# Rotary attention: first head's query and key columns loaded and split alone, tables in halves, other heads split inside the first unit

### What does this kernel compute?

```python
q = jnp.einsum('btm,mhd->bthd', x, w_aq)      # B, T, M, H, D = 2, 1024, 128, 8, 128
k = jnp.einsum('btm,mhd->bthd', x, w_ak)
v = jnp.einsum('btm,mhd->bthd', x, w_av)
q = _rope(q)                                  # halves of a head turned by cos and sin tables
k = _rope(k)
s = jnp.einsum('bihd,bjhd->bhij', q, k) / D_HEAD
s = s - jnp.asarray(INF_APPROX, x.dtype) * mask     # causal
p = jax.nn.softmax(s, axis=-1)
o = jnp.einsum('bhij,bjhd->bihd', p, v)
r = jnp.einsum('bihd,hdm->bim', o, w_ao)
```

### What does the change do?

The loads come in another order: one chunk of x, the first head's 128 columns of the query and key weights, the second chunk, the first halves of both tables, their other halves and the masks, chunks 2 and 3, the value and output weights, and the other seven heads' columns last. The chunks of x are turned one by one within the attention's own order, each in a bank of its own, chunks 2 and 3 after the first four projections. The other heads' 896 columns are split by ACT in steps 0 and 1 and by DVE in steps 4 and 6 of the first unit; the experts' loads and the clearing wait for that (`w_dve` 6 in place of 2). The masks and the copy of x into the accumulator move within GpSimd's order.

```diff
     def sync(sp):
-        sp.dma_start(w32[:, 0, :], wq_d).then_inc(w_loaded, 16)
-        sp.dma_start(w32[:, 1, :], wk_d).then_inc(w_loaded, 16)
+        inp.load(sp, 0)
+        sp.dma_start(w32[:, 0, 0:128], wq_d[:, 0:128]).then_inc(w_loaded, 16)
+        sp.dma_start(w32[:, 1, 0:128], wk_d[:, 0:128]).then_inc(w_loaded, 16)
+        inp.load(sp, 1)
         k.load_tables(sp)
+        inp.load(sp, 2)
+        inp.load(sp, 3)
         sp.dma_start(w32[:, 2, :], wv_d).then_inc(wvo_loaded, 16)
...
-        sp.wait_ge(w_dve, 2)
+        sp.dma_start(w32[:, 0, 128:], wq_d[:, 128:]).then_inc(rest_loaded, 16)
+        sp.dma_start(w32[:, 1, 128:], wk_d[:, 128:]).then_inc(rest_loaded, 16)
+        sp.wait_ge(w_dve, 6)
         early.load(sp, 0, w32)
...
     def load_tables(sp):
-        sp.dma_start(k.cos[:, :], c_cos).then_inc(k.tables, 16)
-        sp.dma_start(k.sin[:, :], c_sin).then_inc(k.tables, 16)
+        sp.dma_start(k.cos[:, 0:512], c_cos[:, 0:512]).then_inc(k.tables, 16)
+        sp.dma_start(k.sin[:, 0:512], c_sin[:, 0:512]).then_inc(k.tables, 16)
+        sp.dma_start(k.cos[:, 512:T], c_cos[:, 512:T]).then_inc(k.late_tables, 16)
+        sp.dma_start(k.sin[:, 512:T], c_sin[:, 512:T]).then_inc(k.late_tables, 16)
+        sp.dma_start(k.tri[:, :, :], c_tri).then_inc(k.late_tables, 16)
...
# PE
-        pe.wait_ge(k.made, k.MADE)
-        pe.wait_ge(set_up, 1)
-        x_ready(pe)
+        pe.wait_ge(k.loaded, 16)
+        inp.turn(pe, 0)
+        inp.turn(pe, 1)
         pe.wait_ge(w_dve, 2)
         for n in ROPED:
+            inp.chunk_ready(pe, PIECES[n][1])
             project(0, 0, n, FIRST[n])
+        inp.turn(pe, 2)
+        inp.turn(pe, 3)
+        inp.chunk_ready(pe, NCH - 1)
         fold()
...
+        pe.wait_ge(k.made, k.MADE)
+        pe.wait_ge(set_up, 1)
         unit(0, 0, first=True)
+        pe.wait_ge(w_dve, 6)
         unit(0, 1)
...
# ACT
+        def first_head():
+            inp.upper(act, 0)
             act.wait_ge(w_loaded, 32)
             for side in range(2):
-                nc.scalar.activation(w16[:, side, 0, :], w32[:, side, :], ACT.Copy, scale=WS).then_inc(w_act, 1)
+                nc.scalar.activation(w16[:, side, 0, 0:128], w32[:, side, 0:128], ACT.Copy, scale=WS).then_inc(w_act, 1)
+            inp.upper(act, 1)
+            inp.upper(act, 2)
+            inp.upper(act, 3)
+            upper(0, 0, ROPED[0])
             for half in range(2):
                 act.wait_ge(w_pe, 1 + half)
...
+        def other_heads(side):
+            act.wait_ge(rest_loaded, 32)
+            nc.scalar.activation(w16[:, side, 0, 128:], w32[:, side, 128:], ACT.Copy, scale=WS).then_inc(w_act, 1)
...
                 next_pieces(upper, h, b, i - 1, last_unit)
+                if first and i < 2:
+                    other_heads(i)
...
# DVE
+        def first_head():
+            inp.lower(dve, 0)
             dve.wait_ge(w_loaded, 32)
             for side in range(2):
+                lower_weights(side, 0, 128, 1 + side)
+            inp.lower(dve, 1)
+            k.tables_ready(dve, 0)
             piece(0, 0, ROPED[0], FIRST[ROPED[0]])
             piece(0, 0, ROPED[1], FIRST[ROPED[1]])
+            inp.lower(dve, 2)
+            inp.lower(dve, 3)
+            k.tables_ready(dve, 1)
+            piece(0, 0, ROPED[2], FIRST[ROPED[2]])
+            piece(0, 0, ROPED[3], FIRST[ROPED[3]])
             for half in range(2):
                 dve.wait_ge(w_act, 5 + half)
...
+        def other_heads(side):
+            dve.wait_ge(rest_loaded, 32)
+            lower_weights(side, 128, H * 128, 7 + side)
...
                 next_pieces(piece, h, b, i, last_unit)
+                if first and i in (4, 6):
+                    other_heads((i - 4) // 2)
...
# GpSimd
-        for c in range(NCH):
-            x_loaded(pool, c)
-        nc.gpsimd.tensor_copy(acc[:, :, :], x[:, :, :]).then_inc(set_up, 1)
+        k.set_masks(pool)
...
         pieces(0, 0)
+        for c in range(NCH):
+            x_loaded(pool, c)
+        nc.gpsimd.tensor_copy(acc[:, :, :], x[:, :, :]).then_inc(set_up, 1)
         early.set_zero(pool)
```

More of the change, by code:

```diff
@@ L102, in constants @@
     k.ln_sems = [sem("ln_" + w) for w in ("var_done", "pool_chain", "rstd_done", "x_done", "transposed", "xT_done")]
-    k.loaded, k.tables = sem("consts_loaded"), sem("tables_loaded")
+    k.loaded, k.tables, k.late_tables = sem("consts_loaded"), sem("tables_loaded"), sem("late_tables_loaded")
     k.params = sem("params_loaded")
@@ L112, in sync, with tables_ready @@
         sp.dma_start(k.ident[:, :], c_ident).then_inc(k.loaded, 16)
-        sp.dma_start(k.tri[:, :, :], c_tri).then_inc(k.loaded, 16)
     def load_tables(sp):
-        sp.dma_start(k.cos[:, :], c_cos).then_inc(k.tables, 16)
-        sp.dma_start(k.sin[:, :], c_sin).then_inc(k.tables, 16)
+        sp.dma_start(k.cos[:, 0:512], c_cos[:, 0:512]).then_inc(k.tables, 16)
[3 more added lines that the diff above has]
+        sp.dma_start(k.tri[:, :, :], c_tri).then_inc(k.late_tables, 16)
+    def tables_ready(eng, half):
+        if half == 0:
+            eng.wait_ge(k.tables, 32)
+        else:
+            eng.wait_ge(k.late_tables, 48)
+    k.tables_ready = tables_ready
     def gpsimd(pool):
@@ L122, in gpsimd, with set_masks @@
         nc.gpsimd.memset(k.half[:, :], -0.5).then_inc(k.made, 1)
-        pool.wait_ge(k.loaded, 32)
+        pool.wait_ge(k.loaded, 16)
+        nc.gpsimd.tensor_copy(k.ident16[:, :], k.ident[:, :]).then_inc(k.made, 1)
+        nc.gpsimd.tensor_copy(k.identh[:, :], k.ident[:, :]).then_inc(k.made, 1)
+    def set_masks(pool):
+        tables_ready(pool, 1)
         nc.gpsimd.tensor_scalar(k.negmask[:, :], k.tri[:, 1, :], -1e30, None, ALU.mult).then_inc(k.made, 1)
         nc.gpsimd.tensor_copy(k.lower16[:, :], k.tri[:, 1, :]).then_inc(k.made, 1)
-        nc.gpsimd.tensor_copy(k.ident16[:, :], k.ident[:, :]).then_inc(k.made, 1)
-        nc.gpsimd.tensor_copy(k.identh[:, :], k.ident[:, :]).then_inc(k.made, 1)
+    k.set_masks = set_masks
     def keep_awake(count, bank):
@@ L320, in early_weights, with rotary_attention @@
     return s
-def rotary_attention(nc, sb, sem, k, x, x16, acc, wq_d, wk_d, wv_d, wo_d, x_loaded, x_ready, early, banks):
+def rotary_attention(nc, sb, sem, k, x, x16, acc, wq_d, wk_d, wv_d, wo_d, x_loaded, inp, early, banks):
     s = Stage()
@@ L362, in rotary_attention @@
     w_loaded = sem("a0_w_loaded")
+    rest_loaded = sem("a0_w_rest_loaded")
     w_act = sem("a0_w_act")
@@ L575, in value @@
                                  ACT.Copy).then_inc(prj_act, 1)
-        def split_weights():
+        def first_head():
+            inp.upper(act, 0)
             act.wait_ge(w_loaded, 32)
             for side in range(2):
-                nc.scalar.activation(w16[:, side, 0, :], w32[:, side, :], ACT.Copy, scale=WS).then_inc(w_act, 1)
+                nc.scalar.activation(w16[:, side, 0, 0:128], w32[:, side, 0:128], ACT.Copy, scale=WS).then_inc(w_act, 1)
[3 more added lines that the diff above has]
+            upper(0, 0, ROPED[0])
             for half in range(2):
@@ L583, in split_weights @@
                 nc.scalar.activation(wvT[:, 512 * half:512 * half + 512], S[half], ACT.Copy).then_inc(w_act, 1)
-            upper(0, 0, ROPED[0])
+            upper(0, 0, ROPED[1])
             for half in range(2):
@@ L620, in unit @@
                 next_pieces(upper, h, b, i - 1, last_unit)
-        split_weights()
-        upper(0, 0, ROPED[1])
+                if first and i < 2:
+                    other_heads(i)
+        first_head()
         upper(0, 0, ROPED[2])
@@ L638, in vector, with lower_weights @@
     def vector(dve):
-        def split_weights():
+        def lower_weights(side, lo, hi, uppers):
+            dve.wait_ge(w_act, uppers)
+            nc.vector.scalar_tensor_tensor(w16[:, side, 1, lo:hi], w32[:, side, lo:hi], WS, w16[:, side, 0, lo:hi],
+                                           ALU.mult, ALU.subtract).then_inc(w_dve, 1)
+        def first_head():
+            inp.lower(dve, 0)
             dve.wait_ge(w_loaded, 32)
             for side in range(2):
[L642 to L645, removed]
+                lower_weights(side, 0, 128, 1 + side)
+            inp.lower(dve, 1)
+            k.tables_ready(dve, 0)
             piece(0, 0, ROPED[0], FIRST[ROPED[0]])
             piece(0, 0, ROPED[1], FIRST[ROPED[1]])
+            inp.lower(dve, 2)
[3 more added lines that the diff above has]
+            piece(0, 0, ROPED[3], FIRST[ROPED[3]])
             for half in range(2):
@@ L691, in unit @@
                 next_pieces(piece, h, b, i, last_unit)
-        split_weights()
-        for n in ROPED[2:]:
-            piece(0, 0, n, FIRST[n])
+                if first and i in (4, 6):
+                    other_heads((i - 4) // 2)
+        first_head()
         unit(0, 0, first=True)
@@ L3072, in program @@
         x16 = sb.big("x16", [128, 2, N], FP16)
[L3074 to L3098, removed]
```

(22 more changed lines are left out.)

### What does the profiler show before the change?

How to read it: one execution, slowest core, us unless ns; L and a number is a source line. 1 busy time by engine, 2 the same in 40 slices (tenths; PEclk the granted TensorE clock), 3 DMA queues, 4 the chain that set the end, 5 groups by cost and what they waited for, 6 DMA issues and landing times.

```text
span 1030.2 us, 22828 instructions
## 1 busy us (share of the span) xinstructions
PE 882.6 (86%) x7812; PEld 634.8 (62%) x7812; DVE 730.9 (71%) x1784; ACT 622.1 (60%) x1154; POOL 414.9 (40%) x494
## 2 busy tenths in 40 slices
PE   5799999999999997877892777899786679999994
PEld 3588778787888776654571555233465456766763
DVE  4777777777777775575787986355568677888886
ACT  3466556656666554523561626788554756888885
POOL 2555454545455541217675314000173412434432
PEclk9899999999999999798896978799998588999998
DMA  6630000100000000312253000000000000010001
GB/s 204 238 111 2 21 20 0 36 0 0 0 0 0 1 1 2 82 29 55 58 183 141 1 1 1 1 2 1 2 1 1 21 1 22 20 31 20 20 10 41
DMA packets 33980, 35.57 MB, mean 35 GB/s; under 512 B 6568, under 2 KB 26496, under 8 KB 33152
## 3 DMA queue, kind: packets, MB, share of 16 engines
q1 hardware_dynamic: 32128, 31.00, 9.4%
q0 software_dynamic: 1792, 3.79, 1.3%
HBM read 23.43 MB, written 11.34 MB: 34 GB/s over the span
## 4 chain that ended last, share of the span: by engine, by line
PE 50%; DVE 20%; POOL 12%; ACT 8%; issue 8%; DMA 2%; POOLq 0%; SPq 0%; DVEq 0%; ACTq 0%
PE psum L518 10%; PE psum L490 5%; PE psum L1516 5%; PE psum L504 4%; PE psum L1528 4%; POOL m_w L1477 3%; PE psum L2251 3%; POOL m_sums L985 3%; ACT x L207 3%; PE psum L470 2%; ACT area L2366 2%; DVE a_nmax L673 2%; POOL area L718 2%; PE psum L465 2%; DVE area L665 2%
## 5 line engine op out<-in xcount | busy, mean ns | idle before, releaser
L602 ACT ACTIVATE area<-psum,a_nmax 128x128 f32<-128x128 f32 (+2 forms) x192 | 104.8, 581 | 110.6 <-DVE a_nmax L673 96.7
L518 PE MATMUL psum<-area 128*128 128x129 f32 x1152 | 157.4, 282 | 3.2 <-DVE acc L684 1.8
L718 POOL TENSOR_TENSOR area<-area 128x512 f32<-128x512 f32 x64 | 81.1, 1267 | 180.5 <-DVE area L666 180.5
L673 DVE TENSOR_REDUCE a_nmax<-psum 128x1 f32<-128x128 f32 (+7 forms) x128 | 97.0, 758 | 70.9 <-PE psum L493 68.9
L518 PEld LDWEIGHTS psum<-area 128*128 128x128 f32 x1152 | 138.6, 192 | 13.4 <-issue 4.0
L198 POOL TENSOR_TENSOR ln_rstd<-ln_var_eps,half_exponent 128x4 f32<-128x4 f32 (+2 forms) x38 | 42.3, 1113 | 224.9 <-DVE ln_var_eps L193 224.4
L490 PE MATMUL psum<-area 128*128 128x512 f16 (+3 forms) x576 | 115.9, 329 | 5.3 <-ACT area L574 3.6
L1616 DVE TENSOR_TENSOR area<-area 128x512 f16<-128x512 f32 x128 | 88.9, 736 | 33.2 <-ACT area L1587 31.6
L1528 PEld LDWEIGHTS psum<-area 128*128 128x128 f16 x1536 | 94.7, 99 | 17.1 <-issue 2.9
L1581 ACT ACTIVATE area<-psum,m_b1T 128x512 f32<-128x512 f32 x128 | 85.6, 688 | 32.0 <-PE psum L1516 16.8
L1516 PE MATMUL psum<-area 128*128 128x512 f16 x384 | 100.0, 399 | 5.5 <-POOL area L1483 4.2
(11 more groups left out here) (340 smaller groups left out, 1658.6 us busy)
## 6 DMA issues: line engine op xcount, KB each, us to landing
m_sums<-area SPq DMA_DIRECT2D x28, 256.0 KB, 3.7
area<-m_sums SPq DMA_DIRECT2D x6, 1024.0 KB, 5.0
m_w<-L_ffn_W_in SPq DMA_DIRECT2D x32, 128.0 KB, 2.1
area<-L_ffn_W_in SPq DMA_DIRECT2D x15, 256.0 KB, 3.3
x<-L_attn_x_in SPq DMA_DIRECT2D x4, 256.0 KB, 4.8
m_rows<-x SPq DMA_DIRECT2D x4, 256.0 KB, 2.4
area<-m_sums SPq DMA_DIRECT2D x4, 256.0 KB, 3.8
out<-x SPq DMA_DIRECT2D x4, 256.0 KB, 2.3
```

The lines of the kernel that those rows point to most:

```text
L518: last = nc.tensor.matmul(o, PT[:, no % RING, j, :], vo[:, b, 4 * g + j, 0:129], start=(g == 0 and j == 0), stop=(4 * g + j == ORDER[p]))
L602: last = nc.scalar.activation(P[:, p % 2, 512 * hf:512 * hf + m], S[sl + hf][:, 0:m], ACT.Exp, bias=nmax[:, p % 2:p % 2 + 1])
L673: nc.vector.reduce_max(nmax[:, p % 2:p % 2 + 1], pairs[p % 2][:, 0:128 * (ORDER[p] + 1)], AX.X, negate=True).then_inc(maxd, 1)
L718: nc.gpsimd.tensor_tensor(qk32[:, r % 2, :], t1[:, (r + 1) % 2, :], t2[:, (r + 1) % 2, :], ALU.add).then_inc(qk_sum, 1)
```

### How fast was the old version?

| | us |
|---|---|
| median of three runs (1025.80 to 1028.41) | 1027.12 |
| the profiled execution, its own time | 1032.0 |
| its span in the trace | 1030.2 |
| PE busy in the span | 882.6 (86%) |
| DVE busy | 730.9 (71%) |
| ACT busy | 622.1 (60%) |
| GpSimd (POOL) busy | 414.9 (40%) |
| granted TensorE clock, mean | 0.919 |

### What was predicted before the run?

It took a chain of waits, with no engine full, to bound the first 33 us. First projection 7.9 us earlier, less 0.5, makes 7.4; less 1.0 in the first unit, 6.4: 1027.1 - 6.4 = 1020.7 us, range 1017.5 to 1024.0.

### What happened to the run time?

New time over old: 0.9920, so faster.

The changed kernel took 1021.52 us (median; 1017.03 to 1023.89) against 1028.41 us (1025.80 to 1032.01) of the kernel before on the same chip: ratio 0.9920, 95% interval 0.9898 to 0.9943. A second set of runs gave 0.9912, 0.9885 to 0.9938. The two medians of the first set differ by 6.9 us; by the ratio and its interval the gain is 8.2 us, 5.9 to 10.5, of 1028.41.

What follows compares the result with a forecast made beforehand.

Steps and rivals of the forecast that it cites:

- First projection at about 7.2 us: Start of the kernel: with the first head's columns loaded and split alone, the first projection starts at about 7.2, 7.9 us earlier.
- the first projection's start is handed on to the scores: First projection to first full-width scores: the earlier start carries over, so scores begin near 25.9, 7.4 us earlier.
- less 0.5 us for the chunks moved behind it: Behind the first projection: turning chunks 2 and 3 (2.2 us PE, 1.4 us DVE) mostly hides; 0.5 us charged.
- the old chain: First 33 us before the change: waits from key weights' landing (11.4) over split, first projection (15.12), then 18.15 to scores (33.27).
- The forecast's way to a slower time: Start-up: late x chunks (4 us), splits stalling PE (3.9), TensorE clock kept low (some 4): about 1031 us; chance 0.03 slower.
- 1.0 us given back in the first unit: First attention unit: splits of 896 columns per side on ACT and DVE mostly hide but sit in order; 1.0 us charged.
- Nothing behind the attention: Stages after the attention: the forecast placed the change in the first 33 us and counted no term for later stages.

### Why was the prediction right, and where its path was not?

The main cause is that the first unit of the attention starts about 8 us earlier, because its one head of weights is loaded and split alone and the rest of the preparation was reordered around it. The first full-width scores began at 25.28 us instead of 33.27, and at 25.39 instead of 33.79 in a second pair of traces. The attention ended 6.8 and 8.7 us earlier, and the kernel took 0.9920 (0.9898 to 0.9943) and 0.9912 (0.9885 to 0.9938) of its former time. Forecast were 6.4 us and 1020.7 us, from 1027.12; measured were 1021.52 us, 6.9 us below the median of the kernel before (1028.41) and 8.2 us by the ratio. The forecast time is thus somewhat closer than the forecast gain, as the kernel before took 1.3 us more in these runs.

- **First projection at about 7.2 us: right.** It started at 7.19 (7.21 in the second trace) instead of 15.12. With both weights loaded and split whole again, all else as changed, it started at 11.36: 1.86 us of the 4.17 are the load, 2.31 the split.
- **That the first projection's start is handed on to the scores, less 0.5 us for the chunks moved behind it: the sum came out (7.93 us earlier became 7.99), the path did not, and that the two lie so close is luck.** The forecast carried the whole start over along the old chain, 18.15 us from the first projection to the scores. The changed kernel needs 18.09, made of other parts. Up to the matmuls that fold the value and output weights it needs 2.78 us more (3.24 in the second pair), as PE has finished the projections and the turns early and waits 2.52 us for the output weights, which land at about 15.1 us. The fold's matmuls and the copy of their result take 1.29 us more (0.75), at the low clock. From there to the scores it needs 4.13 us less (4.14): DVE used to make the last two of the four rotary pieces behind the fold, and now makes them ahead of it, while PE waits. The forecast's sum has none of the three. The last is read from the traces; no run undoes that order alone.
  That the output weights set the pace is shown by runs. With the other heads' 896 KB put ahead of those weights in the queue, the projections started at 7.23 as before the swap, but the fold 2.48 and the scores 3.39 us later. With all four chunks of x turned first, the projections started 3.14 us later and the scores only 1.10. So about 2 of the 7.9 us were slack, give or take the clock's scatter of about a microsecond; but with the whole weights back, the fold waited for DVE's lower half of the fourth chunk of x and the scores came 3.48 us later. The limit passes from the query and key weights to the next load, and both stand close together.
- **What each part brings.** With whole weights in the new order of chunks, tables and rotary pieces the scores began at 28.76: 4.5 of the 8 us remain (the first projection, at 11.36, is already 3.76 us earlier than before), and the kernel took 0.9964 (0.9936 to 0.9992) of its former time. The first head's columns alone, on top of that order, bring the other 3.5, by one trace of each. Turning the chunks one by one, on top of the columns, brings some 1.1 us at the scores and no measurable time: the kernel with all chunks first took 0.9891 (0.9849 to 0.9934) of the time before. The late tables, the masks, and DVE's last two rotary pieces ahead of the fold's lower halves were not undone one at a time.
- **A term that was left out: the clock at the scores and at the fold.** The six matmuls of the first full-width scores took 2.74 us in both traces of the kernel before, at a granted clock of 0.50 (1.2 GHz). In the first trace it had fallen at about 31 us, after PE had waited 3.57 us up to 30.27 and then worked for 1.3. They took 1.47 in both of the changed one, at 1.00 (2.4 GHz). That is 1.27 us gained behind the scores' start. But the low clock did come earlier: the changed kernel's fold, right behind PE's wait for the output weights, ran at 0.50 for part of its matmuls (3.34 us instead of 2.05; 2.80 in the second trace), which is the 1.29 us above. The forecast's way to a slower time, a clock kept low by the more broken start, thus came about at the fold for about a microsecond, and not at the scores. It is not fixed by the program: with both of ACT's late splits in one step, which changes nothing ahead of the scores, the fold's matmuls took 2.05 us.
- **1.0 us given back in the first unit: right for the work, not for the clock.** With both of ACT's splits moved to a step in which ACT waited 2.58 us anyway, 0.83 us less went between the scores and the first result (7.92 against 8.75), about the 0.84 us by which the second split had held up the first copy of a transposed group. DVE's two splits cost little: from the first result to the end of the attention the changed kernel needs 366.27 and 366.28 us, 366.17 and 366.12 before, some 0.1 us more. But in one of two traces of the changed kernel the granted clock fell to 0.50 at 31 us and six score matmuls took 2.44 us instead of 1.30, though PE's waits just ahead were as long in the other (1.31 and 0.87 us; 1.32 and 0.87); that execution needed 1.56 us more up to its first result. From the earlier scores, their faster matmuls, ACT's split and this stretch the gain at the first result adds up: 7.99 + 1.27 - 0.83 - 1.56 = 6.87 us (6.92 measured at the first result) in one pair, 8.40 + 1.27 - 0.83 = 8.84 (8.89 measured) in the other.
- **Nothing behind the attention: not contradicted.** From the layer norm to the end of the span, traces of the kernel before need 621.5 and 618.4 us and those of the changed one 617.8 and 618.7. With two traces each, a gain or loss there of one or two microseconds is neither shown nor ruled out.

The low stretch differs between two executions of one kernel: 1.30 us in one, 2.44 in the other, for the same six matmuls at nearly the same place. The Trainium skill, "TensorE: Matmul & The Clock Gate", section "What's actually happening", says that the number of matmuls run at the low clock varies from run to run of the same kernel; the two traces agree.

Putting the other heads' 896 KB ahead of the output weights in the queue moved the start of the fold, right behind their landing, by 2.48 us, which is about 370 GB/s. The Trainium skill, "DMA: Bandwidth & Descriptors", section "Queues, rings and completion order", says that each DMA engine takes the descriptors of a ring in their order; this run agrees: what was queued ahead was paid for by the load behind it.

### What carries over to other kernels?

When a start-up chain is shortened, look for the load that becomes the next limit before counting the whole shift: here it was the output weights, late in the same queue, and an order of loads is an order of priorities. Work that is moved out of a start costs nothing in a step where its engine waits anyway, and its own length one step later, ahead of a copy on the path (ACT: 2.58 us of waiting in step 0, 0.83 us lost in step 1). A forecast that comes out in sum can hide terms that cancel, as between the first projection and the scores here (2.78 and 1.29 us more, 4.13 less), so check it stretch by stretch. And compare marks inside the program, such as the first full-width scores, in two traces of each kernel: spans of one kernel differed by 2.6 us here.

### What did the runs show of the hardware?

The granted clock's row at the very start is not borne out by the matmuls: it shows 1.00 from 15 to 19 us of the kernel before, while the twelve 512-column matmuls there took 5.28 us, 0.44 each, as the six at 33.27 us did at a row of 0.50 (2.74 us, 0.46 each). At 1.00 in the changed kernel six took 1.47 us, 0.25 each. In the first stretch of these traces we therefore take the level from the duration of a known matmul, not from the row.
